# Mixing stage: attended banks ahead of weight casts, products ahead of reciprocals

## What was changed

Four orders change, and no instruction is added or taken away. ScalarE: in an even step a quarter's three weight casts come after that quarter's attended banks, and the casts of the last quarter come before the last quarter's banks. VectorE: for all tiles of a step but the first, the combination of the tile's products comes before the reciprocal of the tile before; the low part of a quarter of Wr comes one quarter later. Pool: the sum of squares of a tile comes before the unit vector of the tile before, and a step's four gathers come at its start.

```diff
--- before.py
+++ after.py
@@ -1114,14 +1114,17 @@
                     combine(n + 1, 1)
                 if step == 0:
                     pool.wait_ge(ids_in, 16)
-                else:
+                for f in range(N):
+                    gather(step, f)
+                if step:
                     squares_sum(step * T - 1)
                     unit_vector(step * T - 1)
-                for t in range(T):
+                squares_sum(step * T)
+                for t in range(1, T):
                     if t + 1 < T or step + 1 == STEPS:
                         squares_sum(step * T + t)
-                        unit_vector(step * T + t)
-                    gather(step, t)
+                    unit_vector(step * T + t - 1)
+            unit_vector(TILES - 1)
             pool.wait_ge(gathered, 16 * BT * N)
 
         @block.scalar
@@ -1206,11 +1209,13 @@
             for step in range(STEPS):
                 n, half = step // HALF, step % HALF
                 for dt in range(DT):
-                    if half == 0:
-                        high_of_wi(n, dt)
                     attn_high(step, dt, 0)
                     attn_high(step, dt, 1)
                     both_high(step, dt)
+                    if half == 0 and dt < DT - 1:
+                        high_of_wi(n, dt)
+                        if dt == DT - 2:
+                            high_of_wi(n, DT - 1)
                 for t in range(T):
                     i = step * T + t
                     if t == 0 and i:
@@ -1277,15 +1282,20 @@
                     attn_low(step, dt, 0)
                     attn_low(step, dt, 1)
                     both_low(step, dt)
-                    if half == 0:
-                        low_of_re(n, dt)
+                    if half == 0 and dt:
+                        low_of_re(n, dt - 1)
+                if half == 0:
+                    low_of_re(n, DT - 1)
                 for t in range(T):
                     if step + 1 < STEPS:
                         low_of_out(step + 1, 2 * t)
                         low_of_out(step + 1, 2 * t + 1)
-                    if step or t:
-                        reciprocal(step * T + t - 1)
-                    combine(step * T + t)
+                    i = step * T + t
+                    if t == 0 and i:
+                        reciprocal(i - 1)
+                    combine(i)
+                    if t:
+                        reciprocal(i - 1)
             reciprocal(TILES - 1)
 
         @block.tensor
```

## The computation

```python
attn_r = out_r @ Wo_r.T + bo_r
attn_i = out_i @ Wo_i.T + bo_i
R = einsum('bnd,ned->bne', attn_r, int_Wr) - einsum('bnd,ned->bne', attn_i, int_Wi)
I = einsum('bnd,ned->bne', attn_r, int_Wi) + einsum('bnd,ned->bne', attn_i, int_Wr)
# the next stage needs R and I and their unit vector (R, I) / sqrt(R**2 + I**2)
```

## The kernel as it stood

| | value |
|---|---|
| time, median of 3 (lowest, highest) | 3148.94 us (3145.63, 3149.27) |
| the profiled execution: its time, its span | 3149.16 us, 3147.3 us |
| TensorE busy over the span | 95% |
| VectorE, ScalarE, Pool busy over the span | 46%, 46%, 41% |
| mean granted TensorE clock | 0.981 of full speed |
| mixing, first to last matmul | about 2305 to 2792 us |
| the third step, 2435 to 2497 us: TensorE busy | 57.08 of 62 us |
| the fourth step, 2497 to 2557 us: TensorE busy | 59.57 of 60 us |
| store of a unit vector, issue to landing | 5.4 us |

### Profiler output for the unedited kernel

One profiled execution on the slowest core, in us unless ns is written; L12 is line 12 of the kernel. 1 busy time (PEld: TensorE's weight loads), 2 busy tenths in 40 slices (PEclk: granted clock), 3 DMA queues, 4 the chain that ended last, 5 costly groups with the idle time before them and its releaser, 6 DMA issues. The chain is left out here.

```text
span 3147.3 us, 44803 instructions
## 1 busy us (share of the span) xinstructions
PE 2974.6 (95%) x14416; PEld 2457.2 (78%) x14416; DVE 1458.3 (46%) x1726; ACT 1449.6 (46%) x2261; POOL 1282.5 (41%) x1010
## 2 busy tenths in 40 slices
PE   8999999999999999999799999999979999945997
PEld 6888888888888888888688888888857778733776
DVE  1004433102002443300476666666647777748994
ACT  3223645423223554622556566566544554422443
POOL 4444544444444444444323244223154554533220
PEclk9999999999999999999999999999989999978999
DMA  4332333533323233333422233222134334235430
GB/s 154 97 110 94 94 113 117 174 120 117 97 96 108 94 100 114 127 120 120 135 67 67 66 84 77 58 69 73 27 125 152 130 109 159 95 153 195 173 130 7
DMA packets 236336, 339.83 MB, mean 108 GB/s; under 512 B 20433, under 2 KB 127313, under 8 KB 233041
## 3 DMA queue, kind: packets, MB, share of 16 engines
q1 hardware_dynamic: 210448, 281.76, 28.8%
q10 hardware_dynamic: 24768, 56.73, 4.7%
q0 software_dynamic: 1024, 0.07, 0.1%
HBM read 265.08 MB, written 73.40 MB: 108 GB/s over the span
## 5 line engine op out<-in xcount | busy, mean ns | idle before, releaser
L45 POOL TENSOR_TENSOR w_lo<-w_raw,w_hi 128x512 fp32r<-128x512 f32 x548 | 714.6, 1307 | 791.9 <-ACT w_hi L181 791.7
L181 ACT CAST w_hi<-w_raw 128x512 fp32r<-128x512 f32 x548 | 339.3, 623 | 847.3 <-PE enc_mm L40 831.3
L38 PE MATMUL enc_mm<-x_hi,w_hi 128*128 128x512 f32 x1664 | 650.0, 391 | 13.0 <-DVE x_lo L45 12.3
L39 PE MATMUL enc_mm<-x_lo,w_hi 128*128 128x512 f32 x1664 | 648.1, 389 | 0.0
L40 PE MATMUL enc_mm<-x_hi,w_lo 128*128 128x512 f32 x1664 | 647.9, 389 | 0.0
L38 PEld LDWEIGHTS enc_mm<-x_hi,w_hi 128*128 128x128 f32 x1664 | 312.7, 188 | 79.4 <-DVE x_lo L45 12.3
L39 PEld LDWEIGHTS enc_mm<-x_lo,w_hi 128*128 128x128 f32 x1664 | 312.8, 188 | 66.0 <-issue 1.0
L40 PEld LDWEIGHTS enc_mm<-x_hi,w_lo 128*128 128x128 f32 x1664 | 312.8, 188 | 64.9
L45 POOL TENSOR_TENSOR s_lo<-s_raw,s_hi 128x512 fp32r<-128x512 f32 x128 | 161.8, 1296 | 487.5 <-ACT s_hi L533 487.5
L38 PE MATMUL proj_ps<-s_hi,wq_hi 128*128 128x512 f32 x512 | 207.7, 406 | 13.5 <-POOL s_lo L45 12.1
L40 PE MATMUL proj_ps<-s_hi,wq_lo 128*128 128x512 f32 x512 | 201.1, 393 | 0.0
(11 more groups left out here) (214 smaller groups left out, 6174.8 us busy)
## 6 DMA issues: line engine op xcount, KB each, us to landing
w_raw<-w_enc SPq DMA_DIRECT2D x548, 256.0 KB, 2.6
s_raw<-s_both SPq DMA_DIRECT2D x128, 256.0 KB, 3.8
s_both<-s_out ACTq DMA_DIRECT2D x64, 256.0 KB, 2.2
attended<-o_sb SPq DMA_DIRECT2D x128, 128.0 KB, 2.6
o_raw<-attended SPq DMA_DIRECT2D x64, 256.0 KB, 4.0
mixed<-ri_out ACTq DMA_DIRECT2D x32, 512.0 KB, 2.6
units<-mix_unit ACTq DMA_DIRECT2D x32, 512.0 KB, 5.4
unit<-units SPq DMA_DIRECT2D x8, 2048.0 KB, 9.1
```

The costliest lines, as they stand in the source:

```text
L38: nc.tensor.matmul(out, w_hi, x_hi, start=start, stop=False, **more)
L39: nc.tensor.matmul(out, w_hi, x_lo, start=False, stop=False, **more)
L45: return engine.tensor_tensor(lo, full, hi.bitcast(F32), ALU.subtract)
L181: nc.scalar.copy(w_hi[:, ch], w_raw[:, ch]).then_inc(w_hi_made, 1)
```

## Expected

TensorE was taken to bound mixing; three steps at +2.5 us, the first +1, the odd step -2, the last unit vector +1.3 and clock about +1 were summed to roughly +8.5 us: 3157.5 us, range 3148 to 3167.

## Measured

New time over old: 1.0023, so close to no change.

The changed kernel takes 3155.18 us (median of 16 runs, 3153.15 to 3158.92) against 3148.77 us before (16 runs, 3143.98 to 3152.24): the ratio is 1.0023, with a 95% interval of 1.0015 to 1.0031. It is slower by 6.4 us.

A forecast was written before the change was run, and what follows sets the result against it.

The forecast's parts named there:

- The first product of a step with new weights comes later, whatever the first stop was worth: Mixing, even steps: quarter 1's cast, hence the first interaction product, 1.7 to 3.2 us later; three steps +2.5 us, first +1.
- The vanished 1.98 us: Mixing, odd step after the first: TensorE's 1.98 us stop for a bank should vanish, -2 us in the sum.
- ScalarE would be free sooner at every step's end: Mixing, last tile: products before the reciprocal free ScalarE 3.35 us sooner; the strongest way to the other side, about 3144 us.
- The last tile's unit vector, +1.3 us: End of mixing: the last tile's unit vector, now behind the extra Pool work, comes later, +1.3 us.
- About 1 us for lower clock: TensorE in mixing: about 1 us added for a lower clock after longer stops.

## Looking back

### Why the prediction was right, and where it was wrong

The change made the kernel 6.4 us slower, 3155.18 us, where 3157.5 (3148 to 3167) was predicted. The direction and the main mechanism held; three smaller terms of the sum were wrong, and they offset each other, so that the total came this close is in part luck. (The terms as forecast add up to 8.8 us, not 8.5.)

The main cause is the new order of ScalarE's casts: it puts two quarters' casts, which wait for Pool, in front of the last attended bank, and TensorE stops for about 8 us before the first product of every step with new weights. In the changed kernel's trace the banks of these four steps take 8.6 us more and their products, behind the stop, 3.6 us more at a lower clock: 12.2 us. The other steps lose 1.5 us, and the end of the stage wins 7.8. On the kernel before, the order of the casts alone cost 17.0 us (3164.65 us); with the gathers moved, it cost 12.2 us (from 8.1 us below the kernel before to 4.1 us above it).

It is not the only cause that would have been enough. With the gathers moved and the casts as before, the new order of products, reciprocal and unit vectors cost 11.0 us (from -8.1 to +2.9), and both together cost 14.5 us, not 23: each hides most of the other. So taking one of them back from the changed kernel wins little: 3.5 us for the casts, 2.3 us for the chains, each against the kernel before on its own chip, and neither clear of the intervals. The early gathers give 8.1 us back.

**The first product of a step with new weights comes later, whatever the first stop was worth: right.** The forecast was 2.5 us later for three steps (1.7 to 3.2) and 1 us for the first. The traces have +2.3, +2.4 and +2.9 us, and +1.0 (with the casts alone changed +2.8, +3.1 and +3.0, and +1.7). Pool's low part of the first late quarter started 2.5 us later in its step. TensorE's short stops turned into one of 8.1 us in front of the product, because ScalarE waits for Pool's combinations of the last two quarters ahead of the last attended bank. By the Trainium skill, PSUM — Partial Sum Buffer, section Engine vs sequencer instructions, the queues of ScalarE, VectorE and GpSimdE are strict first in, first out; the trace agrees: a bank that TensorE finished around 2459 was read at 2465.40, behind casts whose data Pool had not made. With the last quarter's casts behind the bank, the stop fell from 8.1 to 3.7 us.

**"The vanished 1.98 us" of the second step: right there (0.39 us was left), wrong as a term for all steps that keep their weights.** I looked at one such stop and took the others, 0.86, 0.42 and 0.34 us, to stay. They became 1.16, 1.98 and 1.56 us, so the four steps together lost 1.5 us instead of winning 2. The step that failed is that ScalarE would be free sooner at every step's end. With the unit vector behind the next tile's sum, ScalarE waits for a unit vector (2.5 us) before it may copy the next products out, and a turn of square, sum, unit vector, store and landing takes up to 10.5 us (9.9 at the same place before), against the 8.4 us in which TensorE makes a tile. And VectorE now makes the last tile's reciprocal, 3.35 us, ahead of the low part that frees the next step's first bank. With the casts put back and this order kept, the kernel took 3150.58 us, 11 us more than with the gathers moved alone; it stopped up to 4.1 us at the start of those steps, and of the 3.7 us by which that stop had grown, 1.4 were the reciprocal's and 2.3 the later tile's.

**"The last tile's unit vector, +1.3 us": wrong, in sign and by 9 us.** The end of mixing became 7.8 us shorter. I followed the unit vectors and left out the gathers, which the change also moves. The last gather was issued behind the last unit vector, and Pool could not close the stage until it had landed, 3.3 us later. With the gathers alone moved, 6.3 of the 7.8 us were won: 3.3 behind the last unit vector, and 3.0 before it, where a tile's turn, without its gather of 1 us, took 8.9 us and not 9.9. The new order of products, reciprocal and unit vectors gives the rest (16.5 us from the last weight load to the top stage with the casts put back, 17.9 with that order put back).

**"About 1 us for lower clock": right in kind, too small.** The products of the four steps with new weights took 3.6 us more for the same matmuls. Weight loads at the lower clock (0.26 us and more, where most take 0.19) in these products went from 24 to 46.

**The gathers' effect inside the steps: not in the prediction at all.** Moved alone they won about 5 us there in the trace: a tile's turn got up to 1 us shorter, ScalarE's first cast and the first product of the third step came 1.8 us sooner, and behind the first step's banks no weight load ran at the lower clock. At their new place (in a step with new weights, behind these) they stand, 5 us together, in front of a sum of squares. In the changed kernel the late product hides that; once the product came 4.5 us sooner (last quarter's casts behind its bank) it did not, and the time stayed at 3156.25 us until the sum went ahead of the gathers (3141.84 us).

So the right total has in it two misses of opposite sign, of about 9 us (the end of the stage) and 6 us (3.5 for the other steps, 2.6 for the clock). What stays open: how the 11 us that the new order of the chains costs over the early gathers divide between VectorE and Pool. One step was read from the trace (1.4 and 2.3 us); the two orders were not run apart. And the two profiled executions differ by about 4 us outside mixing, in stages that the change does not touch; the changed kernel's was its slowest, and no run here explains more.

### What to carry to other kernels

An engine that takes its work in order should get what is ready first, and the operation that waits for another engine's slow chain goes behind the last one that TensorE needs, not in front of it. When a change moves several things, cost each moved operation where it left and where it arrives, small ones too: here the gathers, which no arithmetic of this stage waits for, were worth 8 us, and their place in front of a sum cost 14 us once the bigger stop was gone (3156.25 us against 3141.84). Costs that are measured one at a time need not add up: two orders that cost 12 and 11 us cost 14.5 together. A won stop is only won if the next loop (here a store's landing, two buffers back) has slack; compare its turn with TensorE's time for a tile first.

### What the runs showed of the hardware that I had not expected

A gather whose issue took 0.99 us held up the end of a stage: it landed 3.3 us after its issue (2809.71 to 2813.01), Pool then took 3.1 us to close the stage, and the whole was 3.3 us shorter when no gather was last (6.6 and 3.3 us from the last unit vector to the next stage). Stops of one length did not cost one clock: the kernel before has eight weight loads at the lower level (1.2 GHz) behind each of four of its stops of 2.2 us, and none behind two others of the same length; with the early gathers alone there were four stops of 2.2 us and no such load. Behind the stops of about 8 us of the changed kernel there were some every time (9 to 13).
